# Output weights split one stage earlier, a first block in six pieces, a gate that reads PSUM, and fewer unread products

**Profiler page.** One profiled execution on the slowest core, in us unless ns is written; L12 is line 12 of the kernel. 1 busy time (PEld: TensorE's weight loads), 2 busy tenths in 40 slices (PEclk: granted clock), 3 DMA queues, 4 the chain that ended last, 5 costly groups with the idle time before them and its releaser, 6 DMA issues. The chain is left out here.

```text
span 1064.7 us, 32726 instructions; the slowest of 8 cores (1050.6 to 1064.7 us)
## 1 busy us (share of the span) xinstructions
PE 957.8 (90%) x13392; PEld 824.3 (77%) x13392; DVE 647.4 (61%) x1074; ACT 507.4 (48%) x1071; POOL 512.5 (48%) x543
## 2 busy tenths in 40 slices
PE   2199999899899899899989599999999999999687
PEld 1177777899898798578779588888888888888675
DVE  2622321002113674578899678888888789889495
ACT  2144444244342431567888244554554445444375
POOL 2310000000000503476452499999998799889341
PEclk9999999999898999989999899999999999999999
DMA  9356688778840300116455675566666667662772
GB/s 188 79 177 186 190 187 196 222 170 204 214 142 1 110 1 9 70 37 191 128 144 155 175 176 137 139 161 179 183 190 162 158 185 202 179 172 83 208 203 72
DMA packets 150683, 158.67 MB, mean 149 GB/s; under 512 B 72037, under 2 KB 144437, under 8 KB 148598
## 3 DMA queue, kind: packets, MB, share of 16 engines
q1 hardware_dynamic: 144998, 140.96, 49.5%
q10 hardware_dynamic: 5536, 15.61, 5.6%
HBM read 96.91 MB, written 65.25 MB: 152 GB/s over the span
## 5 line engine op out<-in xcount | busy, mean ns | idle before, releaser
L1675 PE MATMUL sc_ps_yd<-sc_xdt,sc_m 64*56 64x32 f32 x5376 | 161.7, 214 | 4.9 <-issue 3.5
L1762 ACT ACTIVATE sc_e<-sc_ps_diff 128x336 f32<-128x336 f32 x224 | 89.0, 449 | 159.8 <-PE sc_ps_diff L1637 159.7
L1675 PEld LDWEIGHTS sc_ps_yd<-sc_xdt,sc_m 64*56 64x56 f32 x5376 | 148.7, 128 | 19.6 <-issue 6.2
L109 POOL TENSOR_TENSOR mo_gl<-space,mo_gh 96x1344 fp32r<-96x1344 f32 x1 | 4.5, 4457 | 235.0 <-ACT mo_gh L715 235.0
L671 DVE TENSOR_TENSOR space<-tp_ps_tp,space 96x448 f32<-96x448 f32 x42 | 23.5, 613 | 139.0 <-PE tp_ps_tp L622 138.2
L1536 POOL TENSOR_TENSOR sc_xdt<-sc_u 128x384 f32<-128x384 f32 x112 | 101.8, 909 | 5.2 <-DMA sc_bz<-bc 2.7
L1545 POOL TENSOR_TENSOR sc_xdd<-sc_xdt,sc_ecum 128x384 f32<-128x384 f32 x112 | 103.8, 926 | 0.0
L661 ACT COPY tp_o<-tp_ps_op 56x896 f32<-56x896 f32 x36 | 59.5, 1653 | 90.1 <-PE tp_ps_op L612 90.1
L1554 POOL TENSOR_TENSOR sc_kept<-sc_state,sc_ecum 128x384 f32<-128x384 f32 x112 | 95.6, 853 | 4.9 <-DVE sc_state L1844 4.9
L1829 DVE TENSOR_TENSOR sc_m<-sc_e,sc_ps_misc 128x672 f32<-128x672 f32 x112 | 94.1, 840 | 5.3 <-PE sc_ps_misc L1644 5.3
L936 POOL TENSOR_TENSOR si_u<-si_u,si_part 128x448 f32<-128x448 f32 x56 | 66.9, 1194 | 53.0 <-ACT si_part L1027 47.7
(11 more groups left out here) (242 smaller groups left out, 2455.3 us busy)
## 6 DMA issues: line engine op xcount, KB each, us to landing
sc_u<-u SPq DMA_DIRECT2D x112, 178.5 KB
y<-sc_y SPq DMA_DIRECT2D x56, 168.0 KB
first<-sc_y SPq DMA_DIRECT2D x52, 168.0 KB
sc_first<-first SPq DMA_DIRECT2D x52, 168.0 KB
so_y<-y SPq DMA_DIRECT2D x22, 336.0 KB, 8.5
toeplitz<-tables SPq DMA_DIRECT2D x56, 126.0 KB
gated_w<-pr_xo SPq DMA_DIRECT2D x56, 126.0 KB
gated_h<-pr_xo SPq DMA_DIRECT2D x56, 126.0 KB
```

The source lines that it names most:

```text
L1675: ins = pe.matmul(yd_ps[half * HALF:half * HALF + SIDE, cols], m_[P][rows, h], xdt[n % NX][rows, cols], start=True, stop=True)
L1762: act.activation(e[n % NE][:, hs].rearrange("p h q -> p (h q)"), diff_ps[:, half, 0:HALF_E], ACT.Exp).then_inc(e_ready, 1)
```

**Starting point.**

| what | value |
| --- | --- |
| time, median of 3 | 1061.23 us (1059.58 to 1065.93) |
| the profiled execution: its time / span of its slowest core | 1066.48 us / 1064.7 us |
| busy, of that span | PE 957.8 us, PEld 824.3, DVE 647.4, POOL 512.5, ACT 507.4 |
| granted TensorE clock, mean of each core | 0.964 to 0.978 |
| Toeplitz stage | about 192 to 345 us of the span |
| mixer output stage | about 346 to 415 us |
| scan output stage | about 992 us to the end |

**Task.**

```python
x = x + layer0(_gn(x), ...)     # x is (8, 56, 56, 192), one image for each core
x = x + layer1(_gn(x), ...)

def layer0(x):                  # the mixer
    p, q, v = silu(x @ p_w.T + p_b), silu(x @ q_w.T + q_b), silu(x @ v_w.T + v_b)
    o1 = toeplitz(q * v, a1)    # along the width, 576 channels
    o2 = toeplitz(q * v, a2)    # along the height
    return (p * (o1 + o2)) @ o_w.T + o_b

def layer1(x):                  # the scan
    xi, z = split(x @ in_proj_w.T); z = gelu(z); xi = gelu(conv3x3(xi))
    y = scan(xi, ...)           # four directions, chunked
    mu, var = y.mean(-1), y.var(-1)          # over 384 channels
    y = (y - mu) / sqrt(var + 1e-05) * out_norm_g + out_norm_b
    return (y * z) @ out_proj_w.T
```

**Change tried.**

- The mixer's output weights `wo` are loaded in two halves on the SyncE queue within the Toeplitz stage and split there into high and low parts by GpSimd, into buffers that live until the mixer output stage is over. The copies by ScalarE and subtractions by VectorE in the mixer output stage go away.
- The mixer output stage's first block is split in six pieces of 96x448: ScalarE makes all high parts, VectorE the low parts of pieces 0, 2, 4, 5, GpSimd those of 1 and 3; TensorE waits for a piece at a time.
- In the scan output stage ScalarE writes gain and bias back into PSUM, and VectorE's gate reads it there, in two instructions (two thirds, one third), where it had read SBUF in one. The shift is computed by two `tensor_scalar` in place of one `scalar_tensor_tensor`.
- The unread products `BUSY[0]` to `BUSY[6]` and `BUSY[14]` of before are gone: after the projections (16), at the start of the Toeplitz stage (24), ahead of its second group (22), at its end (8), in the mixer output stage (29, 9 and 6) and at the start of the scan output stage (52). The others keep their counts.

```diff
+class OutWeights:
+    def __init__(self, nc, ctx):
+        sb = lambda name, shape, dtype=F32: ctx.enter_context(nc.sbuf_tensor(f"ow_{name}", shape, dtype))
+        self.high, self.low = (sb(n, [CP, DC, KC * 128], F32R) for n in ("high", "low"))
+        self.ob = sb("ob", [128, KC])
...
+    def load(self, eng, a, half):
+        after(eng, self.low_ready, half)
+        eng.dma_start(self.w[:], a["wo"][:, self.HALVES[half]]).then_inc(self.loaded, 16)
...
+    def split(self, eng):
+        for half, chunks in enumerate(self.HALVES):
+            eng.wait_ge(self.loaded, (half + 1) * 16)
+            high_part(eng, self.high[:, chunks], self.w[:]).then_inc(self.high_ready, 1)
+            eng.wait_ge(self.high_ready, half + 1)
+            low_part(eng, self.low[:, chunks], self.w[:], self.high[:, chunks]).then_inc(self.low_ready, 1)
...
 def mixer_toeplitz
+                if k in (1, 3):
+                    out_weights.load(sp, a, k // 2)
+
+        @block.gpsimd
+        def _(pool):
+            out_weights.split(pool)
...
-            keep_busy(pe, tp[0][:, 0:128], ident, BUSY[1])
             for k in range(DC):
-                if k == 1:
-                    keep_busy(pe, tp[0][:, 0:128], ident, BUSY[2])
...
             turn(DC - 1, range(NB))
-            keep_busy(pe, op[0][:, 0, 0:128], ident, BUSY[3])
...
 def mixer_out
+            for c in LOWS_P:
+                pool.wait_ge(first_high, c + 1)
+                low_part(pool, gl[0][:, c], p[:, c, 0:BLK], gh[0][:, c]).then_inc(first_p, 1)
             next_weights.split(pool)
...
+            for c in range(DC):
+                act.copy(gh[0][:, c], p[:, c, 0:BLK]).then_inc(first_high, 1)
+            for n in range(1, NB):
...
                 act.copy(gh[n % 2][:], p[:, :, n * BLK:(n + 1) * BLK]).then_inc(high, 1)
-                if n == 0:
-                    act.wait_ge(w_in, 32)
-                    for oc in range(KC):
-                        act.copy(outputs(woh, oc), outputs(wo, oc)).then_inc(w_high, 1)
...
-            low(0)
-            for oc in range(KC):
-                dve.wait_ge(w_high, oc + 1)
-                low_part(dve, outputs(wol, oc), outputs(wo, oc), outputs(woh, oc)).then_inc(w_parts, 1)
+            for c in LOWS_V:
+                dve.wait_ge(first_high, c + 1)
+                low_part(dve, gl[0][:, c], p[:, c, 0:BLK], gh[0][:, c]).then_inc(first_v, 1)
...
-            keep_busy(pe, unread_ps[:], ident, BUSY[4])
             for n in range(NB):
-                pe.wait_ge(parts, n + 1)
-                pe.wait_ge(first_half, 1)
+                after(pe, parts, n)
...
-                    if n == 0:
-                        pe.wait_ge(w_parts, oc + 1)
                     after(pe, x_ready, at - 3)
                     for c in range(DC):
+                        if at == 0 and c in LOWS_V:
+                            pe.wait_ge(first_v, LOWS_V.index(c) + 1)
+                        if at == 0 and c in LOWS_P:
+                            pe.wait_ge(first_p, LOWS_P.index(c) + 1)
...
-            keep_busy(pe, unread_ps[:], ident, BUSY[5])
             gn.tensor(pe)
-            keep_busy(pe, unread_ps[:], ident, BUSY[6])
...
 def scan_out
-                dve.scalar_tensor_tensor(out=shift[:], in0=mv[n % 2][:, :, 0], scalar=-1.0, in1=rstd[n % 2][:], op0=ALU.mult, op1=ALU.mult).then_inc(rstd_ready, 1)
+                for g in range(NG):
+                    ins = dve.tensor_scalar(shift[:, g:g + 1], mv[n % 2][:, g, 0:1], rstd[n % 2][:, g:g + 1], -1.0, ALU.mult, ALU.mult)
+                ins.then_inc(rstd_ready, 1)
...
-                dve.tensor_tensor(mine[:], mine[:], z[:, :, n * LEN:(n + 1) * LEN], ALU.mult).then_inc(g_ready, 1)
+                after(dve, projected, n - 1)
+                for bank, ks in ((0, slice(0, 2)), (1, slice(2, IK))):
+                    ins = dve.tensor_tensor(mine[:, ks], t_bank[n % 2][bank][:, 0:ks.stop - ks.start], z[:, ks, n * LEN:(n + 1) * LEN], ALU.mult)
+                ins.then_inc(g_ready, 1)
...
-                after(pe, aff_ready, (n - 1) * IK)
+                after(pe, g_ready, n - 1)
...
-            keep_busy(pe, t_ps[1][2][:, 0:128], ident, BUSY[14])
...
-                after(act, projected, n - 1)
                 for k in range(IK):
-                    act.activation(gated[s][:, k], t_ps[s][k], ACT.Identity, bias=nb[:, k:k + 1], scale=ng[:, k:k + 1]).then_inc(aff_ready, 1)
+                    act.activation(t_ps[s][k], t_ps[s][k], ACT.Identity, bias=nb[:, k:k + 1], scale=ng[:, k:k + 1]).then_inc(aff_ready, 1)
```

More of the change, by code:

```diff
@@ L90, in sem2 @@
         return [self.sem(f"{name}{i}") for i in range(n)]
-BUSY = (16, 24, 22, 8, 29, 9, 6, 18, 10, 33, 36, 12, 14, 10, 52)
+BUSY = (18, 10, 33, 36, 12, 14, 10)
 def after(eng, sem, count):
@@ L548, in _ @@
             pe.wait_ge(p_silu, NB * DC)
-            keep_busy(pe, p_ps[0][:, 0:128], ident, BUSY[0])
         @block.scalar
@@ L563, in _, with stage, mixer_toeplitz @@
                         act.activation(p[:, c, n * BLK:(n + 1) * BLK], p_ps[m % 2][:], ACT.Silu, bias=pb[:, c:c + 1]).then_inc(p_silu, 1)
-def mixer_toeplitz(nc, p, ahead, gated_w, gated_h, tables, toeplitz, ident):
+class OutWeights:
[3 more added lines that the diff above has]
+        self.ob = sb("ob", [128, KC])
+    HALVES = tuple(slice(half * DC // 2, (half + 1) * DC // 2) for half in range(2))
+    def stage(self, S):
+        self.w = S.sb("ow_w", [CP, DC // 2, KC * 128])
+        self.loaded, self.high_ready, self.low_ready, self.ob_in = (S.sem(f"ow_{n}") for n in ("loaded", "high", "low", "ob_in"))
+    def load(self, eng, a, half):
+        after(eng, self.low_ready, half)
+        eng.dma_start(self.w[:], a["wo"][:, self.HALVES[half]]).then_inc(self.loaded, 16)
+        if half:
+            eng.dma_start(self.ob[:], a["ob"][:]).then_inc(self.ob_in, 16)
+    def split(self, eng):
[4 more added lines that the diff above has]
+            low_part(eng, self.low[:, chunks], self.w[:], self.high[:, chunks]).then_inc(self.low_ready, 1)
+        eng.wait_ge(self.low_ready, 2)
+        eng.wait_ge(self.ob_in, 16)
+def mixer_toeplitz(nc, a, p, ahead, out_weights, gated_w, gated_h, tables, toeplitz, ident):
     with ExitStack() as ctx:
@@ L583, in mixer_toeplitz @@
         summed, o_ready, turned, gate = (S.sem(n) for n in ("summed", "o_ready", "turned", "gate"))
+        out_weights.stage(S)
         block = ctx.enter_context(nc.Block())
@@ L671, in _, with mixer_out @@
                     dve.tensor_tensor(mine, tp[at % NTP][:], mine, ALU.mult).then_inc(gate, 1)
-def mixer_out(nc, a, x, p, ident, scale, next_weights, masks):
+def mixer_out(nc, a, x, p, ident, scale, out_weights, next_weights, masks):
     with ExitStack() as ctx:
@@ L678, in mixer_out @@
         gn = GroupNorm(S, scale)
-        wo = S.sb("wo", [CP, DC, KC * 128])
-        woh, wol = (S.sb(n, [CP, DC, KC * 128], F32R) for n in ("woh", "wol"))
-        ob = S.sb("ob", [128, KC])
+        woh, wol, ob = out_weights.high, out_weights.low, out_weights.ob
         outputs = lambda w, oc: w[:, :, oc * 128:(oc + 1) * 128]
@@ L685, in mixer_out @@
         y_ps = [S.ps(f"y{i}", [128, BLK]) for i in range(2 * KC)]
[L686 to L689, removed]
+        high, parts, y_done, x_ready, stats_done = (
+            S.sem(n) for n in ("high", "parts", "y_done", "x_ready", "stats_done"))
+        first_high, first_v, first_p = (S.sem(n) for n in ("first_high", "first_v", "first_p"))
+        LOWS_V, LOWS_P = (0, 2, 4, 5), (1, 3)
         next_weights.stage(S)
@@ L694, in _ @@
         def _(sp):
-            for t, d in ((wo, a["wo"]), (ob, a["ob"])):
-                sp.dma_start(t[:], d[:]).then_inc(w_in, 16)
             gn.load(sp, a["averages"])
@@ L711, in _ @@
         def _(act):
-            for n in range(NB):
+            for c in range(DC):
+                act.copy(gh[0][:, c], p[:, c, 0:BLK]).then_inc(first_high, 1)
+            for n in range(1, NB):
                 after(act, y_done, (n - 1) * KC)
                 act.copy(gh[n % 2][:], p[:, :, n * BLK:(n + 1) * BLK]).then_inc(high, 1)
-                if n == 0:
-                    act.wait_ge(w_in, 32)
-                    for oc in range(KC):
-                        act.copy(outputs(woh, oc), outputs(wo, oc)).then_inc(w_high, 1)
             gn.scalar(act)
@@ L725, in low @@
                 after(dve, y_done, (n - 1) * KC)
-                dve.wait_ge(high, n + 1)
-                mine = slice(0, DC // 2 if n == 0 else DC)
-                low_part(dve, gl[n % 2][:, mine], p[:, mine, n * BLK:(n + 1) * BLK], gh[n % 2][:, mine]).then_inc(parts, 1)
+                dve.wait_ge(high, n)
+                low_part(dve, gl[n % 2][:], p[:, :, n * BLK:(n + 1) * BLK], gh[n % 2][:]).then_inc(parts, 1)
             def residual(n):
@@ L968, in convolve @@
                 if n == 0:
-                    keep_busy(pe, sum_bank[2][:, 0:128], ident, BUSY[8])
+                    keep_busy(pe, sum_bank[2][:, 0:128], ident, BUSY[1])
```

(17 more changed lines are left out.)

**Forecast.** The prediction took stages as separated by barriers, so a saving inside one reaches the end. Its terms, 5 + 2.9 + 4 + 5 - 5, gave about 12 us less: 1049 us, range 1040 to 1059.

**Outcome.** Run time went down by 1.3%.

The changed kernel takes 1049.43 us (median of four, 1048.26 to 1052.38) where the kernel before takes 1063.58 us with the runs of the same session counted in. The ratio is 0.9868, with a 95% interval of 0.9838 to 0.9898: 14 us less.

What follows compares the result with a forecast made beforehand.

Steps and rivals of the forecast that it cites:

- The mixer output stage's start: Weights split earlier and a first piece a sixth of the copy: products begin some 6 us sooner, counted as 5 us.
- The Toeplitz stage's end: Unread products run from 341.47 to 345.13 us while VectorE is done at 342.20: 2.9 us on the path.
- The unread products ahead of the second group: Toeplitz stage: 44 unread products take 5.04 us of a never-stopping TensorE; counted as 4 us, as next loads may bind.
- VectorE's shift and gate slow because GpSimd's additions overlap: Last stage: 906 ns shifts and 1184 ns gates look like waiting for GpSimd; new forms estimated at 0.3 and 1.0 us.
- 5 us of the last stage's 11 us of VectorE work reach the end: Last stage: VectorE saves 11 us in 14 blocks; TensorE and ScalarE then bind, so 5 us reaches the end.
- The clock, 5 us back: Toeplitz, mixer output and scan output stages may begin at 0.50 without warming products, costing 5 us.
- The way to a slower kernel that I had named: Lower clock lasts some 10 us at four stage starts, costs 20 us; last stage load-bound: 1067 us; no separate chance given.

**Why the prediction was right, and which term was off.**

I forecast 1049 us, 12 us under the 1061.23 us known then; the kernel takes 1049.43 us, 14 us under the 1063.58 us of the kernel before over all its runs beside it. **The main cause is that three separate waits were taken off the path**: output weights and a whole block split ahead of the mixer output stage's first product (8.0 us before it, now 1.3; that edit alone, with the 29 unread products there gone, took 4.8 us off the kernel), unread products behind the last transposes of the Toeplitz stage (its end 2.5 us shorter; all eight rows of unread products taken out alone, 4.9 us off the kernel), and VectorE standing behind GpSimd's additions in the last stage (that stage 6.4 us shorter with both edits alone). The three are 16 us together; the whole change brings 14 us, and fewer unread products ahead of the last stage cost 1.7 us of it. By their intervals, the two shares that are given as time of the kernel are uncertain by some 2.5 us each. That the sum came so near is in part luck: one term of 4 us brought nothing, while the start of the mixer output stage and the last stage brought more than I had counted, the clock took less, and 1.0 us came that I had not counted. Step by step:

- **The mixer output stage's start, counted as 5 us of a 6 us earlier start.** The start came 6.7 us earlier; the edit alone brings 4.8 us, with an interval of 2.5 to 7.1. GpSimd's two pieces, for which I took off 1 us, held nothing: behind the first, products started a steady 0.37 us apart while the granted clock was 0.50, which was for the first 3.9 to 6.6 us.
- **The Toeplitz stage's end, 2.9 us.** It measured 2.5 us (4.2 to 1.7).
- **The unread products ahead of the second group, counted as 4 of 5.04 us.** This is the step that failed: it brought nothing. The second group does start 5.1 us sooner, but the third starts 46.2 us behind the first, before 45.4, and 46.7 with the unread products taken out alone. Loads of 4 x 1176 KB, issued when a group is done, are first used 26.5 to 28.6 us later on the slowest cores, and TensorE has only 18.8 + 3.0 us of work in between. I had seen that the loads might bind and gave them 1 us; they took all 5. An uncounted 1.0 us at the stage's start made up part of it.
- **VectorE's shift and gate slow because GpSimd's additions overlap.** Right, and shown by a run of the kernel before with the additions cut from 384 to 8 columns of each half: 906 to 161 ns and 1184 to 836 ns. My sizes of 1.0 and 0.3 us for the new forms measured 0.98 and 2 x 0.21. In the kernel before one sees it without a run, in timeline rows of the same instruction with and without GpSimd beside it:

```profile
1037.84 1.81 POOL L1963 TENSOR_TENSOR so_acc<-so_y 112x768 f32<-112x768 f32 x1 [1.03 <-DMA so_y<-y]
1037.93 1.74 DVE L1986 SCALAR_TENSOR_TENSOR so_shift<-so_mv,so_rstd 112x2 f32<-112x2 f32 x1
...
1040.67 1.80 POOL L1963 TENSOR_TENSOR so_acc<-so_y 112x768 f32<-112x768 f32 x1 [1.02 <-DMA so_y<-y]
1040.80 2.38 DVE L1996 TENSOR_TENSOR so_gated<-so_gated,oi_z 128x672 f32<-128x672 f32 x1
...
1043.59 0.16 DVE L1986 SCALAR_TENSOR_TENSOR so_shift<-so_mv,so_rstd 112x2 f32<-112x2 f32 x1
...
1047.42 0.86 DVE L1996 TENSOR_TENSOR so_gated<-so_gated,oi_z 128x672 f32<-128x672 f32 x1
```

  The shift that begins 0.09 us behind an addition ends 0.02 us behind it; alone it takes 0.16 us. The gate that begins 0.13 us behind an addition ends 2.38 us later: the addition's remaining 1.67 us, and 0.71 us more, a little less than the 0.82 to 0.86 us it takes alone. The Trainium skill states the rule on its page "SBUF — State Buffer", section "Who interferes with whom": a VectorE instruction with two inputs in SBUF contends with a GpSimd instruction that reads SBUF; one with at most one input in SBUF does not, outside of VectorE's modes that use two ports. The traces agree on both sides: beside the full additions, the gate's larger part with one input from PSUM keeps 599 to 601 ns, and the shift with one tensor input keeps 209 ns.
- **5 us of the last stage's 11 us of VectorE work reach the end.** VectorE's time for shift and gate fell by 10.9 us (29.3 to 18.4), and 4.7 us of that reached the end in the whole change, 6.4 us with the unread products kept. TensorE binds what is left: with both edits alone, the chain of work that ended last is nearly all TensorE's.
- **The clock, 5 us back.** It was some 4 us, and the places are other than I thought. In the Toeplitz stage, where I expected a loss, its products start 97 ns apart at 0.50 and at 1.00. In the mixer output stage the eighteenth product after the first comes 2.2 us later than at full clock, but the seventy-second does not: the kernel before waited there 2.5 to 3.7 us for VectorE's low part of the third block, a wait I had overlooked, and the slower start runs in its place. With the unread products alone taken out the same shows (6.2 us in place of 3.7 to the eighteenth, 18.0 and 17.9 to the seventy-second). The scan inputs start 2.1 us later, since the stage's own 18 unread products run at half clock ahead of the first real one (6.07 us, before 4.16). The scan output stage pays 1.7 us. The Trainium skill's page "TensorE: Matmul & The Clock Gate", Part 1, section "Wait — 56ns, not 53.3ns?", has matmuls of N columns start N / 1.2 GHz apart when cold: an estimate by it is 373 ns for 448 columns, and the trace agrees with 373 ns.

The way to a slower kernel that I had named, four cold starts of 5 us each, did not come: two of the four cost nothing that reaches the end of their stage, and the other two 1.7 and 2.1 us.

**What to carry to other kernels.**

Before warming TensorE, count its real products per microsecond at both granted clocks: if they are equal, warming buys nothing there. Before counting on the removal of unread products between two parts of work, look for what binds next: here a load did, and their 5 us brought nothing. In the same way a start at half clock cost a stage nothing where TensorE would have waited for another engine 18 us later. Where a small VectorE instruction takes several times its size, look in the timeline for a GpSimd instruction that covers it, and give VectorE only one tensor operand in SBUF (the other in PSUM, or a column as a scalar operand). And work on weights that depends on no activation belongs in the stage whose engines idle, not ahead of the first product that needs it.

**What the runs showed of the hardware.**

- The instructions of the Toeplitz products (112x56, f32, two for each product) start 97 ns apart at a granted clock of 0.50 as at 1.00, while 96x448 products start 373 and 201 ns apart. What limits the small ones was not tried.
- Transposes of 56 columns do feel the clock: 56 of them took 2.97 us at 1.00, and 5.46 us in the kernel before, over a stretch granted 0.50.
- Unread products are no safe cure: those at the Toeplitz stage's end ran at 0.50 for all of their 3.66 us on the slowest core before. With them kept and the row of 29 behind them gone, the clock had risen to 1.00 near their end on five of eight cores, and it was back at 0.50 within 1.3 us of the next stage's first real product, after a pause of TensorE of 2.3 us. On the other three it never rose.
- A two-element instruction of VectorE took 160 ns alone and up to 1806 ns with GpSimd adding beside it.
